# A decoder on eight cores: the time mix's weights and products put ahead of the context and the key groups

## The chip, the cores and the metric

The kernel runs on all 8 cores of one Trainium2 chip. Each core computes one row of the batch; the cores exchange nothing. The metric is the device time of the slowest core, in microseconds (us), median over several executions.

## The reference, cut to what matters

Two decoder layers on x of 100 tokens by 512 channels (one batch row), with a context of 722 tokens by 384 channels. All is float32.

```python
# layer 0                                   (layer 1: retention, cross attention of 16 heads of 64, quantised MLP)
h  = layernorm(layernorm(x)) * ln1_g + ln1_b          # the time mix
hp = shift(h)                                          # one token later
k  = (h * mix_k + hp * (1 - mix_k)) @ w_tk
v  = (h * mix_v + hp * (1 - mix_v)) @ w_tv
r  = sigmoid((h * mix_r + hp * (1 - mix_r)) @ w_tr)
x1 = layernorm(x) + r * wkv(time_decay, time_first, k, v)   # a scan over the 100 tokens, per channel
# channel mix: a second layernorm, w_ck (512x2048), relu squared, w_cv, gated by sigmoid(. @ w_cr)
# cross attention: K = ctx @ Wk + bk, V = ctx @ Wv (384x512 each), 16 heads of 32, 100 queries by 722 keys
# mixture of 8 experts, 512 -> 2048 -> 512 each
```

K and V of the context need nothing of x. So the kernel puts their products wherever TensorE would wait for the chain that goes through x.

## The kernel before

Every engine has its own list of instructions, in an order written out by hand, and waits on semaphores. A matrix product in float32 is two instructions (passes) of TensorE for each 128x128 tile of weights.

**The ring and the loads.** `stream()` lists all weight blocks in the order in which they are loaded (1 MB each, `Wk` and `Wv` 0.75 MB). They go into a ring of 7 places; `AT` gives a block's index, `places()` says whose place each block after the seventh takes, and `load_block` waits until that owner is free (`m.free`). All loads are issued by SyncE (SP). The first seven blocks have no such wait. The block after them, `w_cr`, takes the place of `w_tk`, then the MLP's blocks take those of `w_tv`, `w_tr` and `Wk`, then those of the MLP itself. `ctx_t`, the transposed context, comes in two halves of 361 or so columns (`ctx_load0`, `ctx_load1`).

**The time mix (`TimeMix`).** VectorE normalises x twice, with GpSimd computing the inverse deviation (L226), and signals `tm_norm`. TensorE turns the result (`to_channels`, L238); VectorE applies the gains (L349), forms the difference with the shifted tokens (L270) and the three mixes (L274), four instructions for each; these count up `tm_mixed`. TensorE then multiplies with `w_tk`, `w_tv` and `w_tr` (`linear_channels`, L251, 32 passes each), and counts up `tm_mm`. From k on a long chain runs between VectorE and ScalarE, the scan: copy of k (L357), scans and differences, exponentials and a logarithm on ScalarE (L320, L325, L328, L333), a reciprocal, and the product with r (L411), which signals `tm_ry`. `tensor_back` turns it back (L308). The scan is VectorE's and ScalarE's alone, TensorE has only the products of v and r to give to it.

**Keys and values (`KeysValues`, here `kv0`).** 14 groups: groups 0 to 7 are keys (6 passes of 128 weights by 361 or so columns, L822; 0 to 3 use the first half of the context and 4 to 7 the second), groups 8 to 13 are values (6 passes of 512 columns, L825). They go through three banks of PSUM in turn, so that group g waits until ScalarE has copied group g-3 out (L840 for keys, L847 for values). `kv0.tensor(pe, lo, hi)` and `kv0.scalar(act, lo, hi)` do groups lo to hi-1. In the kernel before, groups 0 and 1 lie around the first turn, 2 and 3 between the products of v and of r, 4 to 7 under the scan, 8 under the second norm, 9 under the mixing of the channel mix, and the rest later. ScalarE copies groups 0 and 1 before its first part of the scan, 2 and 3 between the logarithm (L325) and the second exponential (L328), and 4 to 7 after the last exponential.

**The channel mix (`ChannelMix`, `NarrowMLP`).** Norm, turn, mixes, then TensorE's first products straight from the ring (L260). ScalarE and VectorE split the later weight blocks in two parts (L469, L477) for the products at L492. After it come the first cross attention (L936 and on), the experts (L492 again), and the second layer.

**`keep_warm`** multiplies the identity by itself into a bank that nobody reads: n products, 2n passes of 128 columns (L232).

Of the kernel before, what the change touches and what calls it, by code (L numbers as in the profile page):

```python
# [25 lines left out]
KPARTS = (slice(0, KH + KH % 2), slice(KH + KH % 2, NKV))  # L26
# [24 lines left out]
def mlp_order(experts):  # L51

    n, lag = experts * NJ, 2 if experts == 1 else 3
    order = [(0, s) for s in range(lag)]
    for s in range(n):
        if s + lag < n:
            order.append((0, s + lag))
        order.append((1, s))
    return order


def stream():

    blocks = [("kv", "Wk")] + [("w", n) for n in ("w_tk", "w_tv", "w_tr")] + [("kv", "Wv")]
    mlp = [("w", ("L0", second, s)) for second, s in mlp_order(1)]
    blocks += mlp[:2] + [("w", "w_cr")] + mlp[2:]
    blocks += [("w", "Wq"), ("w", "Wo")]
    blocks += [("w", ("moe", second, s)) for second, s in mlp_order(E)]
    blocks += [("kv", "xWk0"), ("w", "rq"), ("w", "rk"), ("w", "rv")]
    blocks += [("kv", "xWk1"), ("kv", "xWv0"), ("kv", "xWv1")]  # L70
    blocks += [("w", "xWq0"), ("w", "xWq1"), ("w", "xWo0"), ("w", "xWo1")]
    for i in range(LAYERS):
        blocks += [("q", i), ("scale", i)]
    return blocks


STREAM = stream()
AT = {b: i for i, b in enumerate(STREAM)}

# [149 lines left out]
def keep_warm(m, pe, bank, n):  # L229

    for _ in range(n):
        pe.matmul(m.ps[:, bank, 0:P], m.ident[:, :], m.ident[:, :], start=True, stop=True)  # L232


def to_channels(m, pe, src, bank, chunks=KC):

    for k in range(chunks):
        last = pe.transpose(m.ps[:, bank, k * S:(k + 1) * S], src[:, k * P:(k + 1) * P], m.ident[0:S, 0:S])  # L238
    return last
# [6 lines left out]
def linear_channels(m, pe, b, src, bank):  # L246

    m.wait_block(pe, b)
    for c in range(KC):
        for k in range(KC):  # L250
            last = pe.matmul(m.ps[:, bank, c * S:(c + 1) * S], m.slot(b)[:, k, c * P:(c + 1) * P], src[:, k, :],  # L251
                             start=k == 0, stop=k == KC - 1)
    return last
# [23 lines left out]
class TimeMix:  # L277
# [11 lines left out]
    def tensor(self, pe, beside):  # L289
        m = self.m  # L290
        pe.wait_ge(m.sem("const_load"), 16)
        keep_warm(m, pe, 7, 7)
        beside(0)
        pe.wait_ge(m.sem("tm_norm"), 1)
        to_channels(m, pe, m.xn, 3).then_inc(m.sem("tm_turn"), 1)
        beside(1)
        for i, b in enumerate(self.blocks):
            if i == 2:
                beside(2)
            pe.wait_ge(m.sem("tm_mixed"), KC * (i + 1))  # L300
            linear_channels(m, pe, b, self.a[:, i], i).then_inc(m.sem("tm_mm"), 1)

# [1307 lines left out]
def build(nc, d):  # L1610
    with ExitStack() as ctx:
        m = Core(nc, ctx, d)
# [21 lines left out]
        tm = TimeMix(m, sb, mixes, state)  # L1634
        cmix = ChannelMix(m, sb, tm, NarrowMLP(m, "L0", 1, pairs, hidden, True, mixes[0][:, 1]))
        kv0 = KeysValues(m, "a", 32, [AT["kv", "Wk"]], [AT["kv", "Wv"]], kt0, vv0, True, (6, 5, 7))
# [11 lines left out]
        def heads_load(sp, i):  # L1648

            sp.dma_start(m.bo_row[:, :], d["bo"][i:i + 1].to_broadcast([S, C])).then_inc(m.sem(f"bo_load{i}"), 16)  # L1650

        with nc.Block() as block:

            @block.sync
            def _(sp):
                sp.dma_start(m.x[:, :], d["x"]).then_inc(m.sem("x_load"), 16)
                sp.dma_start(m.ident[:, :], d["ident"]).then_inc(m.sem("const_load"), 16)
                sp.dma_start(m.ctx_t[:, :, KPARTS[0]], d["ctx"][:, :, KPARTS[0]]).then_inc(m.sem("ctx_load0"), 16)
                m.load_block(sp, AT["kv", "Wk"])
                sp.dma_start(m.par[:, :], d["params"]).then_inc(m.sem("param_load"), 16)  # L1660
                m.load_block(sp, AT["w", "w_tk"])
                m.load_block(sp, AT["w", "w_tv"])
                m.load_block(sp, AT["w", "w_tr"])
                sp.dma_start(m.ctx_t[:, :, KPARTS[1]], d["ctx"][:, :, KPARTS[1]]).then_inc(m.sem("ctx_load1"), 16)
                for b in range(AT["kv", "Wv"], RING):
                    m.load_block(sp, b)
                after = AT["kv", "xWv1"]
                for b in range(RING, len(STREAM)):
                    m.load_block(sp, b)
                    if b == AT["w", "w_cr"] + 2:  # L1670
                        heads_load(sp, 0)
                        moe.sync(sp)
                        ret.sync(sp)
                    if b == after:
                        sp.wait_ge(m.sem("a_out_mm"), 1)
                        heads_load(sp, 1)
                        ffn.sync(sp)
                    if b == AT["scale", 1]:
                        ffn.sync_bias(sp)
                sp.wait_ge(m.sem("f_out"), 1)  # L1680
                sp.dma_start(d["out"], m.x[:, :]).then_inc(m.sem("store"), 16)
                sp.wait_ge(m.sem("store"), 16)

            @block.tensor
            def _(pe):
                tm.tensor(pe, lambda i: kv0.tensor(pe, *((0, 1), (1, 2), (2, 4))[i]))
                kv0.tensor(pe, 4, 8)
                tm.tensor_back(pe)
                kv0.tensor(pe, 8, 9)
                cmix.tensor(pe, lambda pe: kv0.tensor(pe, 9, 10))  # L1690
                kv0.tensor(pe, 10, N0 - 2)
                x0.tensor(pe, lambda i: kv0.tensor(pe, *((N0 - 2, N0 - 2), (N0 - 2, N0 - 1), (N0 - 1, N0))[i]))
                keep_warm(m, pe, 7, 12)
                moe.tensor(pe)
                pe.wait_ge(m.sem("moe_y"), E - 1)
                ret.tensor(pe, lambda pe, i: kv1.tensor(pe, CUTS[i], CUTS[i + 1]))

                def beside(i):

                    if i == 0:  # L1700
                        ffn.turn_factors(pe)
                        kv1.tensor(pe, N1 - 4, N1 - 2)
                        pe.wait_ge(m.sem("f_factor"), 2)
                    else:
                        kv1.tensor(pe, N1 - 2, N1)

                x1.tensor(pe, beside)
                ffn.tensor(pe)

            @block.scalar  # L1710
            def _(act):
                def beside_scans(i):

                    if i == 0:
                        act.wait_ge(m.sem("param_load"), 16)
                        kv0.scalar(act, 0, 2)
                    if i == 2:
                        kv0.scalar(act, 2, 4)
                    if i == 4:
                        kv0.scalar(act, 4, 8)  # L1720

                def beside_heads(i):

                    if i < 2:
                        kv0.scalar(act, N0 - 2 + i, N0 - 1 + i)

                tm.scalar(act, beside_scans)
                cmix.scalar(act, lambda: kv0.scalar(act, 8, 10))
                kv0.scalar(act, 10, N0 - 2)
                x0.scalar(act, lambda: moe.scalar_ahead(act), beside_heads)  # L1730
                moe.scalar(act)

                act.wait_ge(m.sem("moe_turn"), E * NJ)
                act.wait_ge(m.sem("moe_hg"), E * NJ)
                kv1.high(act, 0)
                act.wait_ge(m.sem("moe_h_low"), E * NJ)
                act.wait_ge(m.sem("moe_b_mm"), E * NJ - 1)
                kv1.high(act, 1)
                ret.scalar(act, lambda i: kv1.scalar(act, CUTS[i], CUTS[i + 1]))
                kv1.scalar(act, CUTS[2], kv1.done[0])  # L1740
                kv1.high(act, 2)
                kv1.scalar(act, kv1.done[0], kv1.done[1])
                kv1.high(act, 3)
                kv1.scalar(act, kv1.done[1], N1 - 4)
                x1.scalar(act, lambda: kv1.scalar(act, N1 - 4, N1 - 2), lambda i: kv1.scalar(act, N1 - 2, N1) if i == 0 else None)
                ffn.bias_high(act, (m.sem("b_kv_mm"), N1))
                ffn.scalar(act)
# [139 lines left out]
```

## Time and profile before

| | |
|---|---|
| median of 3 runs | 491.77 us (489.8 to 492.01) |
| profiled execution | 486.92 us, its slowest core's span 485.1 us |
| spans of the 8 cores | 481.6 to 485.1 us |
| busy share of the span | TensorE 94%, VectorE 68%, ScalarE 58%, GpSimd 36% |
| HBM read | 110.42 MB, 228 GB/s over the span |

Times in the trace are counted from the span's first instruction, and those below are of core 1, the slowest, if no other is named. TensorE's busy time is no measure of its speed: in the first 16 us the same passes last twice as long as later.

### The profile page before, as it was taken

What the parts mean: (1) busy time and instruction counts of PE and PEld (TensorE: products, weight loads), DVE (VectorE), ACT (ScalarE), POOL (GpSimd) and SP (SyncE); (2) the same over time, 40 slices, a digit from 0 to 9 for tenths busy, and PEclk for the clock granted to TensorE, in tenths of its full rate; (3) what the DMA queues carried; (4) which work ended last, traced back from release to release, by engine and by line L of the source; (5) the groups of instructions that cost most, each with busy time, mean ns of one, the idle gap of its engine ahead of it and who ended that gap; (6) DMA issues with size and microseconds to landing.
All of it is one profiled execution on the core that took longest, in us unless ns stands there. A gap on an engine that the chain in (4) does not pass through costs nothing.

```text
span 485.1 us, 6876 instructions; the slowest of 8 cores (481.6 to 485.1 us)
## 1 busy us (share of the span) xinstructions
PE 458.2 (94%) x2667; PEld 320.7 (66%) x2667; DVE 328.2 (68%) x424; ACT 281.2 (58%) x368; POOL 172.8 (36%) x71
## 2 busy tenths in 40 slices
PE   2899999999999999999999999998999999999996
PEld 2684475566777777777777777768898786664332
DVE  3478784599469898999899989883022125645754
ACT  0271772678379888988898889843143216631111
POOL 1000000820004465656575757500004123840880
PEclk9999999999999999999999999999999999999999
DMA  7995497070099999999999999999375206626220
GB/s 191 333 324 210 140 303 251 1 259 4 3 328 332 328 325 342 348 351 335 353 327 331 334 351 346 344 336 250 66 251 183 86 1 200 230 75 196 84 89 18
DMA packets 19532, 111.08 MB, mean 229 GB/s; under 512 B 2312, under 2 KB 3336, under 8 KB 7724
## 3 DMA queue, kind: packets, MB, share of 16 engines
q1 hardware_dynamic: 19500, 110.63, 68.7%
q8 instruction: 22, 0.36, 0.3%
q14 instruction: 10, 0.08, 0.1%
HBM read 110.42 MB, written 0.20 MB: 228 GB/s over the span
## 4 chain that ended last, share of the span: by engine, by line
PE 75%; DVE 8%; DMA 7%; ACT 4%; issue 3%; POOL 3%; SPq 0%; POOLq 0%; DVEq 0%; ACTq 0%
PE ps L492 35%; PE ps L825 7%; DMA ring<-in_kv 5%; PE ps L251 5%; PE ps L822 4%; PE ps L936 4%; PE ps L963 4%; PE ps L950 3%; PE ps L260 3%; PE ps L238 3%; PE ps L1183 2%; DMA ring<-in_qw 2%; PE ps L1562 2%; POOL ring L1490 1%; POOL ring L1493 1%
## 5 line engine op out<-in xcount | busy, mean ns | idle before, releaser
L477 DVE TENSOR_TENSOR pairs<-ring,pairs 128x2048 fp32r<-128x2048 f32 x67 | 160.5, 2403 | 17.9 <-ACT pairs L469 16.9
L469 ACT ACTIVATE pairs<-ring 128x2048 fp32r<-128x2048 f32 x70 | 133.6, 1913 | 7.3 <-PE ps L492 7.0
L632 POOL TENSOR_TENSOR hp<-hg,hp 128x400 fp32r<-128x400 f32 x29 | 82.6, 2848 | 79.0 <-ACT hp L566 79.0
L492 PE MATMUL ps<-pairs,hp 128*100 128x512 f32 x432 | 107.4, 398 | 0.6 <-DVE hp L574 0.5
L492 PE MATMUL ps<-pairs,xp 128*100 128x512 f32 x396 | 97.2, 394 | 0.0
L492 PEld LDWEIGHTS ps<-pairs,hp 128*100 128x100 f32 x432 | 68.3, 165 | 26.0 <-DVE hp L574 1.9
L492 PEld LDWEIGHTS ps<-pairs,xp 128*100 128x100 f32 x396 | 64.9, 164 | 26.4 <-issue 0.5
L226 POOL TENSOR_TENSOR rstd<-mv,power 100x1 f32<-100x1 f32 x11 | 6.1, 554 | 187.9 <-DVE mv L218 187.9
L1077 DVE TENSOR_SCALAR_CACHE_REDUCE pr<-ps 100x724 f32<-100x724 f32 (+1 forms) x32 | 27.9, 909 | 13.7 <-PE ps L936 13.7
L1490 POOL TENSOR_SCALAR ring<-ring 128x2048 f32<-128x2048 int32 x5 | 26.9, 5370 | 18.4 <-DMA ring<-in_qw 18.1
L541 ACT ACTIVATE hs<-ps 100x512 f32<-100x512 f32 x36 | 21.5, 598 | 13.6 <-PE ps L492 13.4
L1493 POOL TENSOR_TENSOR ring<-ring 128x2048 f32<-128x2048 f32 x5 | 22.8, 4556 | 12.2 <-DMA ring<-in_scales 11.8
L936 PE MATMUL ps<-kt,qh 64*100 64x361 f32 (+2 forms) x128 | 23.4, 483 | 2.0 <-DVE pr L1077 1.3
L1562 PE MATMUL ps<-ring,xt 128*100 128x512 f32 x48 | 22.1, 602 | 3.4 <-ACT xt L1580 1.6
L1033 ACT ACTIVATE pr<-pr,nmax 100x722 f32<-100x722 f32 x16 | 14.3, 894 | 18.6 <-DVE pr L1077 18.6
L847 ACT ACTIVATE vv<-ps 128x512 f32<-128x512 f32 (+1 forms) x18 | 10.6, 592 | 24.5 <-PE ps L825 24.5
L1020 ACT ACTIVATE pt<-ps 128x500 f32<-128x500 f32 (+1 forms) x40 | 17.6, 482 | 7.8 <-PE ps L950 7.8
L963 PEld LDWEIGHTS ps<-pt,vv 128*32 128x32 f32 (+1 forms) x384 | 16.7, 123 | 7.9 <-ACT pt L1020 7.2
L251 PE MATMUL ps<-xt,ring 128*128 128x100 f32 x160 | 18.5, 276 | 3.5 <-ACT xt L1396 1.8
L822 PE MATMUL ps<-ctx_t,ring 128*128 128x362 f32 (+1 forms) x48 | 17.2, 512 | 4.8 <-DMA ring<-in_kv 4.8
L963 PE MATMUL ps<-pt,vv 128*32 128x100 f32 (+1 forms) x384 | 19.7, 251 | 1.5 <-ACT pt L1020 1.4
L251 PEld LDWEIGHTS ps<-xt,ring 128*128 128x128 f32 x160 | 18.1, 192 | 4.3 <-issue 2.2
(202 smaller groups left out, 669.2 us busy)
## 6 DMA issues: line engine op xcount, KB each, us to landing
ring<-in_w SPq DMA_DIRECT2D x85, 1024.0 KB, 11.3
ring<-in_qw SPq DMA_DIRECT2D x6, 1024.0 KB, 8.8
ring<-in_scales SPq DMA_DIRECT2D x24, 256.0 KB
ring<-in_kv SPq DMA_DIRECT2D x6, 768.0 KB, 13.5
lb<-in_lora_b SPq DMA_DIRECT2D x4, 384.0 KB, 14.9
ctx_t<-in_ctx SPq DMA_DIRECT2D x1, 543.0 KB, 7.7
ctx_t<-in_ctx SPq DMA_DIRECT2D x1, 540.0 KB, 17.4
bo_row<-in_bo SPq DMA_DIRECT2D x2, 200.0 KB
```

Source lines behind the costliest of these rows:

```text
L251: last = pe.matmul(m.ps[:, bank, c * S:(c + 1) * S], m.slot(b)[:, k, c * P:(c + 1) * P], src[:, k, :], start=k == 0, stop=k == KC - 1)
L469: ins = act.activation(self.pair(i)[:, 0, part], m.slot(self.raw[i])[:, part], ACT.Copy)
L477: eng.tensor_tensor(self.pair(i)[:, 1], m.slot(self.raw[i]), self.pair(i)[:, 0].bitcast(F32), ALU.subtract).then_inc(self.split(i)[0], 1)
L492: last = pe.matmul(self.m.ps[0:S, bank, :], src[:, a, k, :], w[:, b, k, :], start=start and k == 0 and a == b, stop=stop and k == KC - 1 a ...
L632: pool.tensor_tensor(self.hp[:, t % 2, 1], self.hg[:, t % 2], self.hp[:, t % 2, 0].bitcast(F32), ALU.subtract).then_inc(self.sem("h_low"), 1)
L822: last = pe.matmul(m.ps[:, bank, 0:part.stop - part.start], w[pw][:, k, c * P:(c + 1) * P], ctx[pc][:, k, part], start=first, stop=final)
L825: last = pe.matmul(m.ps[0:self.rows(j), bank, :], ctx[pc][:, k, j * P:j * P + self.rows(j)], w[pw][:, k, :], start=first, stop=final)
L936: last = pe.matmul(self.scores(j)[:, n, 0:part.stop - part.start], self.qh[rows, p, :], self.kv.kt[rows, c, part], start=True, stop=True)
L963: last = pe.matmul(m.ps[r:r + D, self.value_bank(p), c * S:(c + 1) * S], self.kv.vv[:, k, self.head(p, j), :], self.pt[:, j * KVC + k, :], ...
L1077: dve.tensor_scalar(to, self.scores(j), least, None, op, ALU.min, accum_out=self.nmax(p, j)).then_inc(self.sem("scores"), 1)
L1490: own(pool.tensor_scalar(q, q.bitcast(I32), 7.5, None, ALU.subtract))
L1562: last = pe.matmul(self.bank(i), m.xt[:, k, :], m.slot(self.q[i])[:, k, :], start=False, stop=k == KC - 1)
```

## The change

Three things are reordered, all in the first part of the kernel. No product, copy or load is added or left out, apart from 13 more identity products (`keep_warm` 7 becomes 8, and a new burst of 12 stands between the turn and the first product of the time mix).

- Loads: `params`, `w_tk` and `w_tv` are issued ahead of the first half of the context and `Wk`. `Wk` moves from first to fourth in the stream.
- TensorE: the time mix's products of k and v come before any key group. Groups 0 and 1 lie before the product of r, 2 to 5 under the scan, 6 and 7 after `tensor_back`, 8 and 9 under the channel mix's mixing.
- ScalarE: groups 0 and 1 are copied where 2 and 3 were (between L325 and L328), and 2 to 7 after the last exponential.

```diff
 def stream():
-    blocks = [("kv", "Wk")] + [("w", n) for n in ("w_tk", "w_tv", "w_tr")] + [("kv", "Wv")]
+    blocks = [("w", n) for n in ("w_tk", "w_tv", "w_tr")] + [("kv", "Wk"), ("kv", "Wv")]
...
     def tensor(self, pe, beside):
         m = self.m
         pe.wait_ge(m.sem("const_load"), 16)
-        keep_warm(m, pe, 7, 7)
-        beside(0)
+        keep_warm(m, pe, 7, 8)
         pe.wait_ge(m.sem("tm_norm"), 1)
         to_channels(m, pe, m.xn, 3).then_inc(m.sem("tm_turn"), 1)
-        beside(1)
+        keep_warm(m, pe, 7, 12)
         for i, b in enumerate(self.blocks):
             if i == 2:
-                beside(2)
+                beside()
...
                 sp.dma_start(m.ident[:, :], d["ident"]).then_inc(m.sem("const_load"), 16)
-                sp.dma_start(m.ctx_t[:, :, KPARTS[0]], d["ctx"][:, :, KPARTS[0]]).then_inc(m.sem("ctx_load0"), 16)
-                m.load_block(sp, AT["kv", "Wk"])
                 sp.dma_start(m.par[:, :], d["params"]).then_inc(m.sem("param_load"), 16)
                 m.load_block(sp, AT["w", "w_tk"])
                 m.load_block(sp, AT["w", "w_tv"])
+                sp.dma_start(m.ctx_t[:, :, KPARTS[0]], d["ctx"][:, :, KPARTS[0]]).then_inc(m.sem("ctx_load0"), 16)
+                m.load_block(sp, AT["kv", "Wk"])
                 m.load_block(sp, AT["w", "w_tr"])
...
-                tm.tensor(pe, lambda i: kv0.tensor(pe, *((0, 1), (1, 2), (2, 4))[i]))
-                kv0.tensor(pe, 4, 8)
+                tm.tensor(pe, lambda: kv0.tensor(pe, 0, 2))
+                kv0.tensor(pe, 2, 6)
                 tm.tensor_back(pe)
-                kv0.tensor(pe, 8, 9)
-                cmix.tensor(pe, lambda pe: kv0.tensor(pe, 9, 10))
+                kv0.tensor(pe, 6, 8)
+                cmix.tensor(pe, lambda pe: kv0.tensor(pe, 8, 10))
...
                 def beside_scans(i):
-                    if i == 0:
-                        act.wait_ge(m.sem("param_load"), 16)
+                    if i == 2:
                         kv0.scalar(act, 0, 2)
-                    if i == 2:
-                        kv0.scalar(act, 2, 4)
                     if i == 4:
-                        kv0.scalar(act, 4, 8)
+                        kv0.scalar(act, 2, 8)
```

## Rows read from the trace of the kernel before

**Rows 1.** Chain that ended last, core 1, first 50 us: start, length, what.

```profile
2.32 9.91 DMA ring<-in_kv
...
12.37 3.90 PE ps L822 x6
...
19.71 3.83 PE ps L251 x32
...
23.56 0.59 DVE tm_k L357
...
41.93 0.66 PE ps L308 x4
...
45.70 0.57 PE ps L238 x4
...
49.27 7.11 PE ps L260 x16
```

**Rows 2.** Spans of the cores: span, TensorE's granted clock.

```profile
core 1: 485.1 us, clock 0.999
...
core 6: 481.6 us, clock 0.998
```

**Rows 3.** Timeline of core 1: start, length, engine, line, operation, count, idle before.

```profile
4.21 3.35 PE L232 MATMUL ps<-ident 128*128 128x128 f32 x14 [4.21 <-DMA ident<-in_ident]
...
8.19 0.55 DVE L220 TENSOR_SCALAR xn<-u,mv,rstd 100x512 f32<-100x512 f32 x1 [0.67 <-POOL rstd L226]
...
16.46 2.02 PE L822 MATMUL ps<-ctx_t,ring 128*128 128x362 f32 x6
...
34.16 7.45 PE L822 MATMUL ps<-ctx_t,ring 128*128 128x360 f32 x24
...
42.41 2.74 PE L825 MATMUL ps<-ring,ctx_t 128*128 128x512 f32 x6
```

**Rows 4.** TensorE's timeline of core 1, 128 to 134 us: a burst of 12 identity products.

```profile
130.64 2.84 PE L232 MATMUL ps<-ident 128*128 128x128 f32 x24
```

**Rows 5.** TensorE's timeline of core 6, 9 to 18 us.

```profile
9.92 3.96 PE L822 MATMUL ps<-ctx_t,ring 128*128 128x362 f32 x6 [2.79 <-DMA ring<-in_kv]
13.67 0.87 PE L238 MATMUL ps<-ident,xn 100*128 100x100 f32 x4
14.34 2.69 PE L822 MATMUL ps<-ctx_t,ring 128*128 128x362 f32 x6
17.64 0.58 PE L251 MATMUL ps<-tm_a,ring 128*128 128x100 f32 x3 [0.60 <-DVE tm_a L274]
```

**Rows 6.** Windows from the start, core 1: busy times, then PEclk, DMA share, GB/s.

```profile
0.00:9.05 9.05, 3.35 (x14) 3.06 (x14) 3.75 (x14) 0.00 (x0) 1.39 (x7) 1.00 0.64 159
...
0.00:16.50 16.50, 7.48 (x25) 5.53 (x26) 3.75 (x14) 0.14 (x1) 1.39 (x7) 1.00 0.80 232
```

**Rows 7.** Timeline of ScalarE and VectorE in the scan, core 1.

```profile
24.17 1.18 ACT L317 ACTIVATE tm_a<-tm_k,par 128x100 f32<-128x100 f32 x4 [5.10 <-DVE tm_k L357]
...
27.10 0.87 ACT L320 ACTIVATE wkv_t<-wkv_t 128x800 f32<-128x800 f32 x1 [1.75 <-DVEq L368]
...
28.38 1.28 ACT L325 ACT_TABLE_LOAD   x1
29.68 0.54 ACT L325 ACTIVATE wkv_q<-wkv_q 128x404 f32<-128x404 f32 x1
...
32.69 0.87 ACT L328 ACTIVATE wkv_t<-wkv_t 128x800 f32<-128x800 f32 x1
...
34.35 0.58 DVE L394 TENSOR_TENSOR wkv_t<-wkv_t,tm_v 128x400 f32<-128x400 f32 x1
```

**Rows 8.** DMA issues of core 1 from 41 to 50 us: KB, us to landing.

```profile
ring<-in_w SPq DMA_DIRECT2D x1, 1024.0 KB, 6.0
```

**Rows 9.** ScalarE's timeline in the channel mix, core 1.

```profile
54.73 1.92 ACT L469 ACTIVATE pairs<-ring 128x2048 fp32r<-128x2048 f32 x1
```

**Rows 10.** Waits of the load queue: who waited for whom, us, times, longest.

```profile
SPq L191 <- PE ps L1183: 32.2, 1, 32.2
```

## The prediction

> **What bounds the kernel now.** I read the page first: TensorE is busy 94% of the span, so the kernel is a row of TensorE work with a few holes, and an edit pays only by closing holes or by moving work into them. The diff touches the first 50 us only, so I then read the chain that ended last, from its start to the channel mix [rows 1]. The reader is to see that it begins with 9.9 us of waiting for `Wk`, then goes through key group 0 (12.37), which the time mix does not need, then the turn and the mixes to the product of k at 19.71, and from k at 23.56 through the scan to `tensor_back` at 41.93. Between the last two TensorE only fills time with keys. So the first part ends 49.27 - 19.71 = 29.6 us after the product of k starts, and that start is set by a transfer and a product that have nothing to do with it.
>
> **The first step, when the product of k starts.** It needs three things.
> - The mixes. The normed x is ready at 8.19 + 0.55 = 8.74 [rows 3], so the turn can start at 8.8 instead of behind group 0 (16.1). TensorE is free then: the first burst, 14 passes in 3.35 us from 4.21 on [rows 3], gets two more, 0.5 us, and ends at 8.0. Turns at TensorE's lower pace last 0.87 us [rows 5], to 9.7. In the kernel before the mixes of k followed the turn by 3.1 us (turn over at 16.6, product at 19.71 [rows 1]; the gains and mixes are VectorE's and do not change). That gives 12.8.
> - The weights. Ahead of and with `w_tk` lie x, the identity, the parameters and 1.05 MB: 1.43 MB. The kernel before had moved 159 GB/s x 9.05 us = 1.44 MB by 9.05 [rows 6]. From there to 16.5 it moved 0.32 MB per us (3.83 MB by 16.5). A block lands later than its last byte by that count: up to `Wk` it is 1.61 MB, reached near 9.6, and `Wk` landed at 2.32 + 9.91 = 12.2 [rows 1], so 2.6 us. `w_tk` lands by 11.6 and `w_tv` (1.05 MB) 3.3 us later. Not late.
> - The new burst, 24 passes, which stands in front of the product in TensorE's order. At full pace such a burst takes 2.84 us [rows 4]; at the pace of the first one (14 in 3.35 us, 0.22 each after the tail [rows 3]) 5.3 us. From 9.5 on that ends at 12.2 or 14.8. So the product of k starts between 12.8 and 14.8, and the clock decides where.
>
> The clock column prints 1.00 there, but the passes tell the level: group 0 took 3.90 us on core 1 and group 1 2.02 us [rows 1, 3], that is 1.2 and then 2.4 GHz. Core 1 rose about 3.7 us into its stretch from 12.37. Core 6 worked from 9.92 and still had part of group 1 at the low level, 2.69 us [rows 5], so it rose 5 to 6 us in. The new stretch begins with the turn at 8.8. With core 1's delay it rises at 12.5: 13 passes slow, 11 fast, the burst ends at 13.7. With core 6's delay the burst is slow to its end, 14.8. The slowest of eight cores counts, so I take 14.1, nearer to the late ones. The start moves from 19.71 to 14.1: **5.6 us gained**, bounds 4.9 and 6.9.
>
> A rule would give another number: the Trainium skill, "TensorE: Matmul & The Clock Gate", section "Wait — 56ns, not 53.3ns?", has 107 ns for a 128-column matmul at the low clock. By it the whole burst would last 2.6 us, end at 12.1, and hide behind the mixes. The rows' 0.22 us per pass [rows 3] is twice that, and I go by the rows.
>
> **The scan, as long as before.** From the product of k to the product of r TensorE does what it did (k, v, two key groups, r), and ScalarE's copies of the two groups stand where those of groups 2 and 3 stood. The second exponential ends at 32.69 + 0.87 = 33.56 and is first needed at 34.35 [rows 7]: 0.8 us of slack, kept. One thing is new. ScalarE's first activation was a key copy, far ahead; now it is L317, and the table load falls there, on the scan's side branch. L317 starts at 24.17 and takes 1.18 [rows 7]; with 1.28 for the load, the price of the one before L325 [rows 7], it ends at 26.6, and L320 begins at 27.10. It hides by 0.5 us. Were that cover gone, it would cost its 1.3. The product of v needs `w_tv` at 14.1 + 3.8 = 17.9, after it landed. Groups 0 and 1 need `Wk`: 3.82 MB, and 232 GB/s x 16.5 us = 3.83 MB [rows 6], so it lands at 16.5 + 2.6 = 19.1; the groups are due at 14.1 + 7.4 = 21.5 (k takes 3.8 [rows 1], and v as many passes). Under the scan go four key groups, as before (7.45 us [rows 3]), through the banks in the same rhythm. So `tensor_back` too moves by 5.6. **Cost 0**, from 0 to 1.3.
>
> The Trainium skill, "ScalarE: Activation LUTs", section "What ACT_TABLE_LOAD costs", has 1283 ns for the load and 1380 ns of drain, 2.66 us for a switch. By it L317 would end at 28.0 and the scan lose 0.9 us. The trace has the 1.28 but L325 starting 1.30 after the load began [rows 7], so I leave the drain out.
>
> **After the scan, work comes back.** Two key groups that lay ahead of the product of k must now go somewhere. Before, one value group (2.74 us) lay between `tensor_back` and the second turn at 45.70, and the turn waited for VectorE [rows 1, 3]. Now two key groups lie there, 2 x 1.83 from the 7.45 for four: from 42.41 to 46.07 in the old count. The turn is late by 0.4. Then two value groups instead of one precede the channel mix's products: turn 0.4, groups 2 x 2.58 (2.74 less the tail): 51.6 instead of 49.27. **2.4 us given back**, 0.4 of it at the turn and 2.0 behind it. This is certain unless TensorE would have waited anyway; it had 0.4 us of idle there. Behind the products of the channel mix nothing was waiting for less: ScalarE's copies of groups 8 and 9 end with the groups, and its weight splits then start 0.7 us after TensorE's products instead of 1.4 us.
>
> **The loads behind.** The block that takes `Wk`'s place waits for group 7, now behind `tensor_back`: 46.2 in the old count. The same block took 6.0 us to land [rows 8], 52.2, and is split at 54.73 [rows 9], now 2 us later. No wait. SP has nothing else queued behind it that is due sooner.
>
> **Does it last to the end?** The loads for the experts wait for the end of the attention (SP waited 32.2 us on L1183 [rows 10]), so they move with TensorE. And the cores show it: core 6 started its product of k at 17.64, 2.1 us ahead of core 1 [rows 1, 5], and its span is 3.5 us shorter [rows 2]. A lead is kept.
>
> **The sum.** 5.6 - 0 - 2.4 = 3.2 us. The profiled execution is 486.9 (span 485.1), so 483.7 (span 481.9). The runs' median lies 4.9 above the profiled one; I take the 3.2 off it: 491.8 - 3.2 = **488.6**, 0.65% faster. A measurement of this kernel can tell about 0.5%, 2.5 us, from no change, so this is near the edge.
>
> **Rivals.**
> - *The burst hides.* The clock rises within the first burst or the turn. For it: nothing forbids it, and the mixes come only at 12.8. Against: the first burst's 3.35 us [rows 3] left both core 1 and core 6 slow in group 0 [rows 1, 5]. Gain 6.9 - 2.4 = 4.5: 487.3. By the skill's 107 ns it would come out like this too.
> - *The clock comes late.* The burst is slow to its end and the products of k and v begin slow; turns show 0.87 against 0.57 [rows 1, 5], a factor of 1.5, so k's 3.8 us would cost up to 1.9 more. Gain 4.9 - 2.4 - (0 to 1.9) = 0.6 to 2.5: about 490.3. With the table load on the chain, the same place.
> - *The lead is lost later.* Eight cores reading the same stream may be held at the experts by HBM, not by TensorE. Then 491.8, no change. Against it: core 6.
> - *Slower: ScalarE held by groups 0 and 1.* Their copies stand ahead of the second exponential, so a late `Wk` stops the scan. In the old count the two groups began at 27.1, behind k and v, and L328 ended at 33.56 [rows 7], 6.5 later, groups, a copy and the table load included. So `Wk` + 6.5 must not pass 14.1 + (34.35 - 19.71) = 28.7: it decides from 22.2 on, and the change is a loss from 25.4 on. A landing of 28.5 would give 494.9. My count says 19.1.
>
> **How the numbers follow.** Forecast 0.50 (gain 2.5 to 4.2; 487.6 to 489.3), burst hidden 0.15, clock late 0.16, lead lost 0.13, slower 0.06. Faster by over 0.5%: 0.45 + 0.15 and a little of the third, 0.61. Within: 0.33. Slower: 0.06. Range 486.6 to 491.3: it leaves out the slower case, most of the lost lead, and the far end of the hidden burst.
>
> **What would show it.** Right: the product of k (L251) first at 13.7 to 14.8, a burst of 24 in front of it at mixed pace, `tensor_back` near 36.3, the second turn behind TensorE's own work, L260 near 46. Wrong: L251 waiting for `ring<-in_w`, L840 waiting for TensorE before L328, a table load between L317 and L320, L260 early and the end not.

## The result: 0.9% faster

The changed kernel takes 486.21 us in the median of 5 runs (485.67 to 487.64), the kernel before 491.77. The medians lie 5.6 us apart; the text goes by the ratio, which comes with an interval: 0.9909, 95% [0.9893, 0.9925], that is 4.5 us less (3.7 to 5.3), against 3.2 forecast. One execution of the kernel before, of 553.76 us, is a disturbed one and is left out of the ratio. A second comparison, below, gave 0.9917 [0.9890, 0.9944].

The profiled executions alone would have said the opposite. These are spans of three of the changed kernel's eight cores; the longest of all, core 6, is longer than core 1 of [rows 2].

```profile
core 5: 480.8 us, clock 0.998
core 6: 485.8 us, clock 0.992
core 7: 482.7 us, clock 0.995
```

So the two traces are read stage by stage, not by their ends. The answer to [rows 1, 3] is TensorE's timeline of core 6 of the changed kernel (start, length, line, count):

```profile
4.73 3.79 PE L232 MATMUL ps<-ident 128*128 128x128 f32 x16 [4.73 <-DMA ident<-in_ident]
8.69 0.93 PE L238 MATMUL ps<-ident,xn 100*128 100x100 f32 x4 [0.18 <-DVE xn L220]
9.42 3.55 PE L232 MATMUL ps<-ident 128*128 128x128 f32 x24
...
12.80 7.30 PE L251 MATMUL ps<-tm_a,ring 128*128 128x100 f32 x64
19.94 3.84 PE L821 MATMUL ps<-ctx_t,ring 128*128 128x362 f32 x12
23.62 3.71 PE L251 MATMUL ps<-tm_a,ring 128*128 128x100 f32 x32
27.16 7.47 PE L821 MATMUL ps<-ctx_t,ring 128*128 128x362 f32 x24
34.93 0.65 PE L307 MATMUL ps<-ident,tm_a 128*100 128x128 f32 x4 [0.29 <-DVE tm_a L410]
35.41 3.80 PE L821 MATMUL ps<-ctx_t,ring 128*128 128x360 f32 x12
39.05 0.51 PE L238 MATMUL ps<-ident,xn 100*128 100x100 f32 x4
39.39 5.34 PE L824 MATMUL ps<-ring,ctx_t 128*128 128x512 f32 x12
44.57 7.03 PE L260 MATMUL ps<-ring,tm_a 128*100 128x512 f32 x16
```

(Lines behind 290 are one lower than before.) From the turn on TensorE has next to no hole up to the channel mix: the rows without a bracket waited for nothing. The start of the product of k (L251) differs by core, and the burst in front of it (L232 x24) says why. It lasts 2.87 us on the four cores where the clock was already up, 3.55 on core 6, 4.2 and 4.4 on cores 1 and 2, and 4.74 on core 7, the latest of the eight:

```profile
4.36 3.78 PE L232 MATMUL ps<-ident 128*128 128x128 f32 x16 [4.36 <-DMA ident<-in_ident]
8.95 0.93 PE L238 MATMUL ps<-ident,xn 100*128 100x100 f32 x4 [0.81 <-DVE xn L220]
9.67 4.74 PE L232 MATMUL ps<-ident 128*128 128x128 f32 x24
14.24 3.94 PE L251 MATMUL ps<-tm_a,ring 128*128 128x100 f32 x34
```

ScalarE's timeline of core 6 answers to [rows 7]. The table load that the forecast put on the side branch, behind the wait for k, runs at 0.72 us, ahead of that wait. The work around the second exponential is as before (L327 ends at 26.56, and VectorE's next instruction on its result starts at 27.36).

```profile
0.72 1.28 ACT L316 ACT_TABLE_LOAD   x1 [0.72 <-PEq L1875]
17.18 1.18 ACT L316 ACTIVATE tm_a<-tm_k,par 128x100 f32<-128x100 f32 x4 [15.17 <-DVE tm_k L356]
20.11 0.87 ACT L319 ACTIVATE wkv_t<-wkv_t 128x800 f32<-128x800 f32 x1 [1.75 <-DVEq L367]
...
23.13 1.25 ACT L839 ACTIVATE kt<-ps,par 128x362 f32<-128x362 f32 x2
24.40 1.28 ACT L327 ACT_TABLE_LOAD   x1
25.69 0.87 ACT L327 ACTIVATE wkv_t<-wkv_t 128x800 f32<-128x800 f32 x1
```

The same places read on all eight cores, median and slowest, in us:

| start, or end where it says so | before | changed | difference of medians |
|---|---|---|---|
| first product of k (L251) | 19.2, 19.8 | 12.9, 14.2 | -6.3 |
| `tensor_back` | 41.4, 42.0 | 35.1, 36.4 | -6.3 |
| second turn | 45.2, 45.8 | 39.2, 40.5 | -6.0 |
| channel mix's products (L260) | 48.8, 49.4 | 44.8, 46.0 | -4.0 |
| end of the first attention | 130.3, 130.9 | 126.2, 127.4 | -4.1 |
| last product of the experts, end | 326.0, 326.4 | 322.5, 324.9 | -3.4 |
| `xWk1` split by ScalarE, end | 330.3, 331.4 | 328.3, 329.1 | -2.0 |
| its successor `xWv0` split, end | 352.7, 353.8 | 351.6, 354.6 | -1.1 |

(`xWk1` and `xWv0` are weight blocks of the second layer's cross attention, which ScalarE splits in two parts.) The lead is whole for 80 us, up to the end of the first attention. Some 0.7 us of it are gone at the experts' last product, and most of what is lost is lost right behind it, at the split of `xWk1`. There the chain of the kernel before ran like this (core 1):

```profile
314.40 15.40 DMA ring<-in_kv
...
329.91 1.49 ACT kv_high L785
...
334.44 7.39 PE ps L251 x64
```

and that of the changed kernel like this (core 6):

```profile
310.41 17.09 DMA ring<-in_kv
...
327.60 1.49 ACT kv_high L784
...
332.13 10.42 PE ps L251 x64
```

Between these two cores the load of `xWk1` is issued 4.0 us earlier and lands only 2.3 us earlier, behind other loads in the queue. Then the retention's first products (64 passes) take 10.4 instead of 7.4 us. Windows over that stretch, of core 6 and core 1 of the changed kernel (busy TensorE, its clock, DMA share, GB/s), say why:

```profile
332.20:342.50 10.30, 10.30 (x65) 0.69 0.70 144
332.20:342.50 10.30, 10.30 (x71) 1.00 0.77 165
```

Core 6 had idled 3.5 us before these products and came to them at the clock's low level; core 1 idled 2.3 us and did not. On four other cores, behind 2.0 to 2.9 us of idle time, the clock fell within these products; each of them lost 1.6 us, core 6 3.0. It is a matter of the single execution, as the repeats show.

### The profile page after: what moved, and what is told of

Read it like the earlier page. It is cut to its first block, busy times and chain, and to the rows that moved or that the text cites. A ratio compares the mean times of both kernels' runs of the same rounds, so it can differ in the third digit from the quotient of the medians.

```text
span 485.8 us, 6925 instructions; the slowest of 8 cores (480.8 to 485.8 us)
## 1 busy us (share of the span) xinstructions
PE 462.9 (95%) x2693; PEld 327.5 (67%) x2693; DVE 327.3 (67%) x424; ACT 281.4 (58%) x368; POOL 172.6 (36%) x71
## 4 chain that ended last, share of the span: by engine, by line
PE 75%; DMA 8%; DVE 6%; ACT 5%; issue 3%; POOL 3%; POOLq 0%; DVEq 0%; ACTq 0%
PE ps L491 31%; PE ps L824 8%; PE ps L251 5%; PE ps L821 4%; PE ps L935 4%; PE ps L962 4%; DMA ring<-in_kv 4%; DMA ring<-in_w 3%; PE ps L949 3%; PE ps L1561 3%; PE ps L260 3%; PE ps L238 3%; PE ps L1182 2%; ACT pairs L468 1%; PE ps L232 1%
## 5 line engine op out<-in xcount | busy, mean ns | idle before, releaser
L540 ACT ACTIVATE hs<-ps 100x512 f32<-100x512 f32 x36 | 21.4, 596 | 12.9 <-PE ps L491 12.3
L251 PE MATMUL ps<-xt,ring 128*128 128x100 f32 x160 | 21.6, 303 | 5.1 <-ACT xt L1395 3.5
L846 ACT ACTIVATE vv<-ps 128x512 f32<-128x512 f32 (+1 forms) x18 | 10.7, 592 | 25.8 <-PE ps L824 25.8
L251 PEld LDWEIGHTS ps<-xt,ring 128*128 128x128 f32 x160 | 21.1, 218 | 6.0 <-ACT xt L1395 3.8
L232 PE MATMUL ps<-ident 128*128 128x128 f32 x112 | 16.8, 310 | 4.7 <-DMA ident<-in_ident 4.7
L962 PE MATMUL ps<-pt,vv 128*32 128x100 f32 (+1 forms) x384 | 19.7, 251 | 1.5 <-ACT pt L1019 1.4
```

Of the source, the lines that this page charges most:

```text
L962: last = pe.matmul(m.ps[r:r + D, self.value_bank(p), c * S:(c + 1) * S], self.kv.vv[:, k, self.head(p, j), :], self.pt[:, j * KVC + k, :], ...
```

## The experiments

Each was timed against the kernel before on the same chip; ratios are to it. That kernel's median was 489.17 us beside `a_again`, `b_again`, `loads_only` and `order_only`, 489.31 beside `no_burst`, `late_start`, `warm_wait` and `split_later`, and 489.04 beside `long_first`, `before_split_later` and `long_first_split_later`.

### Both kernels again

> The changed kernel once more, nothing edited. Theory (the first part's gain of 4 us is carried to the end, less what the waits at the end of the experts take): 0.9% faster than the kernel before, and in the profile the channel mix's first product (L260) near 45. Rival (the gain is lost at the experts' loads, and the measured 0.9% came from disturbed runs of the kernel before): within 0.3% of it. Also looked for: whether TensorE's clock is lower again around 331 to 335 us, which cost four cores 1.6 us and one 3.0 us in the first profile.

> The kernel before once more, nothing edited: the ratio is 1.000 within 0.2% and shows what the comparison can tell. Theory: its medians of 491.8 lie above its profiled 486.9 because in most executions TensorE's clock falls while it waits at the end of the experts, as on cores of the changed kernel; then this profile, if it is a slower one, shows products at half pace near 333 us. Rival: the difference lies in the first 20 us, where the time to the product of k varies by core.

Measured: the changed kernel 484.47 us, ratio 0.9917 [0.9890, 0.9944]; the kernel before 489.20 us, ratio 1.0002 [0.9979, 1.0026]. The gain is real. In the second pair of profiles L260 starts at 44.5 (median) and 45.7 (slowest) against 49.1 and 49.7, and this time the lead is kept to the end: the last product of the experts 322.1 against 326.2, `xWk1` split at 326.9 against 331.2, median span 480.5 against 484.9. No core of the changed kernel had a low clock in the retention, but two of the kernel before did (1.6 us on each). So this happens to both kernels, and both theories on the spread of the kernel before hold a part: the start of its product of k ranged by core over 2.2 us in one profile and 2.4 in the other, and the clock at the retention cost some cores 1.6 more. Neither explains all of the 4.9 us by which the first three runs' median lay above the first profile; that stays open.

### The two halves of the change

`loads_only` is the kernel before with its loads in the new order, `order_only` the changed kernel with them in the old:

```diff
 loads_only (order_only is the reverse, on the changed kernel)
-    ctx_t first half, Wk, params, w_tk, w_tv
+    params, w_tk, w_tv, ctx_t first half, Wk
     w_tr, ctx_t second half, Wv, ...
```

> Only the loads reordered, TensorE's and ScalarE's order as before. Theory: Wk lands at 19.1 instead of 12.2, group 0 still stands ahead of the turn, so the product of k moves from 19.7 to 26.6: 7 us slower, 498.5 (+1.4%). Rival (the loads are the gain by themselves, because w_tk and w_tv come early): no slower than the kernel before.

Measured: 495.0 us, ratio 1.0141 [1.0110, 1.0173], 6.9 us slower (5.4 to 8.5). The chain of core 4, the slowest:

```profile
3.74 14.41 DMA ring<-in_kv
...
18.28 3.96 PE ps L822 x6
...
26.00 3.83 PE ps L251 x32
```

`Wk` landed at 18.2 and the product of k started at 26.0 (median of the cores 26.0, latest 26.2), near the 19.1 and 26.6 forecast.

> The changed order of TensorE and ScalarE with the loads as in the kernel before. Theory: w_tk has 2.77 MB up to its end and lands near 15.8, w_tv near 19, so the product of k starts at 15.8 instead of about 13 to 14: 2 to 3 us slower than the changed kernel, still 1 to 2 us faster than the kernel before (489.5 to 490.5). Rival (the loads don't matter, the burst already ends late): same as the changed kernel, 486 to 487.

Measured: 489.05 us, ratio 1.0001 [0.9972, 1.0031]. The whole gain is gone, where the theory had left 1 to 2 us of it. TensorE's timeline of core 6 shows what it had missed:

```profile
8.74 2.87 PE L232 MATMUL ps<-ident 128*128 128x128 f32 x24
15.14 10.35 PE L251 MATMUL ps<-tm_a,ring 128*128 128x100 f32 x64 [3.53 <-DVE tm_a L274]
```

The product of k starts at 15.1 instead of 12.8. That is near the 15.8 forecast, but for another reason: the chain of this core has it wait for `params`, which land at 11.7, and then for the mixes. So the parameters, 0.1 MB queued behind the 1.3 MB of the context's first half and `Wk`, set the start, and not `w_tk`. But TensorE has then idled 3.5 us, its clock has fallen, and k and v take 10.4 us instead of 7.4. Four of the eight cores lose 1.6 to 3.0 us this way, a fifth 0.4. In the median core L260 still starts 1.1 us earlier than in the kernel before (47.7 against 48.8), on the slowest 0.6 later (49.9 against 49.4), and the time, which is the slowest core's, shows no gain. Neither half gains by itself: the order needs the loads early, and the loads need the order.

### The burst in front of the product of k

```diff
 no_burst
         to_channels(m, pe, m.xn, 3).then_inc(m.sem("tm_turn"), 1)
-        keep_warm(m, pe, 7, 12)
 late_start
-        keep_warm(m, pe, 7, 12)
+        keep_warm(m, pe, 7, 36)
 long_first
-        keep_warm(m, pe, 7, 8)
+        keep_warm(m, pe, 7, 10)
```

> The changed kernel without the new burst of 12 between the turn and the product of k. Theory (the burst costs little itself and keeps the clock up for the products): the product of k starts with the mixes at 12.2 to 12.8 on every core, but on cores whose clock is still low, or falls in the idle 3 us, the products of k and v run at half pace, 1.5 times as long, up to 3.5 us later at the end of v; on the slowest core 1 to 3 us worse than the changed kernel, ratio to the kernel before about 0.995. Rival (the burst only stands in the way, its end is later than the mixes by up to 1.4 us): 0.5 to 1 us better than the changed kernel, ratio 0.990.

Measured: 488.59 us, ratio 0.9982 [0.9958, 1.0005]. The product of k does start earlier (12.5 median, 13.2 slowest). But on all eight cores TensorE has then waited 3.09 us, the 64 passes of k and v take 9.4 to 10.7 us instead of 7.3 to 7.4, and k ends later than in the changed kernel (copy of k at 19.2 in the median instead of 16.8). Core 5:

```profile
8.73 0.93 PE L238 MATMUL ps<-ident,xn 100*128 100x100 f32 x4 [0.81 <-DVE xn L220]
12.75 10.54 PE L251 MATMUL ps<-tm_a,ring 128*128 128x100 f32 x64 [3.09 <-DVE tm_a L274]
```

The burst that computes nothing is worth 3.6 us against the first result and 3.2 against the second, give or take 1.4, most of the gain; the theory had 1 to 3. In the traces L260 comes 2.3 to 2.8 us later, so the upper part of the 3.6 may be noise.

> The changed kernel with a burst of 36 instead of 12, 48 passes more at 0.111 us, so that the product of k starts 5.3 us later, near 18 us, with nothing else changed. Theory (a microsecond at the start is a microsecond at the end): 5.3 us slower than the changed kernel, so 1 us slower than the kernel before, ratio 1.002, and L260 near 50. Rival (part of a shift is swallowed by the load that ScalarE waits for at the end of the experts): under 4 us slower than the changed kernel, ratio below 0.999.

Measured: 490.44 us, ratio 1.0019 [1.0003, 1.0036]. Core 5:

```profile
9.59 9.60 PE L232 MATMUL ps<-ident 128*128 128x128 f32 x72
19.03 7.17 PE L251 MATMUL ps<-tm_a,ring 128*128 128x100 f32 x63
```

The product of k starts 5.3 us later in the median (18.2 against 12.9), L260 at 49.9, and the ratio moves by 0.0110 against the first result and 0.0102 against the second, 5.4 and 5.0 us. A shift of 5.3 us in the first part is carried to the end within the error of about 1 us; the rival, which had under 4, is out.

> The changed kernel with a first burst of 10 instead of 8, 4 passes more, 0.85 us, in front of the wait for the normed x, where TensorE idles from 8.1 to 8.7. Theory (the start of the product of k is set by when the clock rises, and the longer first burst makes it rise near 8 on more cores, five of eight before): the turn is not later by more than 0.2 us, the slowest core's product of k starts at 13 instead of 14.2; 0.5 to 1 us faster than the changed kernel, ratio 0.990. Rival (the rise is a matter of chance by core): no change, or 0.2 us slower by the turn.

Measured: 485.20 us, ratio 0.9911 [0.9889, 0.9933]. In its profile the clock rises by 10.7 us on every core, and the slowest product of k starts at 13.2 instead of 14.2, L260 at 45.0 instead of 46.0, so the step works as the theory says. But the time does not tell it from the changed kernel: 1 us is 0.2%, half the width of the interval, so what it gains stays open.

That the rise is chance alone, the rival, is not borne out: with a first burst of 16 passes (the changed kernel twice, `warm_wait`, `split_later`) the second burst began at the low clock on 17 of 32 cores and the latest product of k started at 14.0 to 14.7. With 20 passes (this run and `long_first_split_later`) all 16 cores had the high clock by 10.7 us and the latest started at 13.2 and 12.7.

One thing was not tried: a burst in the kernel before, up to its wait for `Wk`. Its group 0 took 3.90 us and group 1 2.02 [rows 1, 3], so the clock alone might give up to 1.9 us there (an estimate from these two rows). It can't give the 5.6 us by which the product of k came earlier on the slowest core.

### The wait at the end of the experts

```diff
 warm_wait (in Retention.tensor)
         between(pe, 1)
+        keep_warm(m, pe, 0, 12)
         pe.wait_ge(m.sem("ret_xt"), 1)
 split_later (ScalarE's list; before_split_later: the same edit on the kernel before)
-                kv1.high(act, 1)
-                ret.scalar(act, lambda i: kv1.scalar(act, CUTS[i], CUTS[i + 1]))
+                def beside_retention(i):
+                    kv1.scalar(act, CUTS[i], CUTS[i + 1])
+                    if i == 1:
+                        kv1.high(act, 1)
+                ret.scalar(act, beside_retention)
```

> The changed kernel with 12 more identity products ahead of TensorE's wait for the retention's input (24 passes, 2.7 us, in a wait of 2 to 3.5 us). Theory (idle time there lets the clock fall in some executions, 1.6 or 3 us each time): the clock stays up on all cores, and the median is up to 1 us lower than the changed kernel's with a narrower spread; ratio to the kernel before 0.989. Rival (the clock there makes no difference to the slowest core): no change, or 0.3 us slower where the wait was short.

Measured: 484.64 us, ratio 0.9910 [0.9888, 0.9933]. The clock stayed up on all cores there, but it did too in the second profile of the unedited kernel, and the ratio is the changed kernel's. Inconclusive: an effect under 1 us would not show.

> The changed kernel with one more move, at the end of the experts: ScalarE splits the second layer's second key block (xWk1) after it has copied the retention's input, instead of before. Theory (at this place the end waits for a load that nothing needs yet: ScalarE stands 6 to 7 us in front of xWk1 and holds the retention's input): the retention's first product comes 2.6 to 3 us earlier, TensorE idles under 2 us there, the clock does not fall; 3 to 4 us faster than the changed kernel, ratio to the kernel before about 0.984. Rival (the retention's own weights, behind the same queue of loads, land no earlier): no change.

Measured: 481.71 us, ratio 0.9857 [0.9833, 0.9881], by the ratios 2.5 and 2.9 us below the changed kernel's two results, somewhat less than the 3 to 4 expected. The chain of core 0 has no load in it from 295 us to the retention:

```profile
319.68 3.02 PE ps L491 x12
322.70 4.42 PE ps L821 x27
327.12 0.34 PE ps L238 x4
327.47 1.52 PE ps L821 x9
328.99 7.12 PE ps L251 x64
```

TensorE goes from the experts' last product through keys to the turn and to the retention without a hole. On cores 1 and 2 of this kernel the clock was low at another place: the experts' last 12 passes took 4.6 us there instead of 3.0, behind waits for ScalarE and VectorE in turn.

> The kernel before with only the move of the split of xWk1 behind the copy of the retention's input. Theory (the wait there is a place of its own, independent of the first part, and wider the further TensorE is ahead of the loads): the move alone gains 2 to 3.5 us, slightly less than on the changed kernel (where it gained 2.9 against it); ratio 0.993 to 0.996. Rival (the wait exists only because the first part was made shorter): no change.

Measured: 485.74 us, ratio 0.9929 [0.9906, 0.9953], 3.5 us less (2.3 to 4.6): the wait is a place of its own, in both kernels. That it is wider behind a shorter first part is not shown, as the two gains agree within their intervals.

> The changed kernel with both: the first burst of 10 and the later split of xWk1. Theory (two separate places, gains add): ratio to the kernel before 0.984 to 0.986, no clock fall between 330 and 345. Rival (the end of the experts is bound by the loads, so that a further lead in front of it is lost): the same as the later split alone.

Measured: 481.73 us, ratio 0.9840 [0.9816, 0.9863], the best of all: 7.8 us below the kernel before, by the ratios 3.4 and 3.8 below the changed one's two results. No clock fell between 330 and 345 us. Against the later split alone, 0.9857, the difference is inside the intervals.

## Why the prediction was right, and where its sizes were off

**The start of the product of k** was the step on which all hung. Forecast for the slowest core 14.1, measured 14.2 and 14.0 in the two profiles; bounds 12.8 to 14.8, measured 12.3 to 14.2 over all cores. On the slow cores it came as worked out: in the first profile the clock rose between 12.4 and 13.6 us on cores 1, 2 and 7, against 12.5 or later in the forecast, and the end of the burst set the start.

On the other five the picture was wrong. The forecast let the stretch that counts begin with the turn at 8.8. But on four cores the clock was up by 8.9 us, before the turn or with it, and on core 6 from 10.9. A turn then takes 0.56 us and not 0.87, and on the four cores the product waited for the mixes, to 12.4 to 13.0. The reason given against the rival "the burst hides" was that the first burst had left group 0 slow; but in the kernel before 2.8 us of idle time (core 6) and 4.8 us (core 1) lay between that burst and group 0, and here at most 1.1 lie between it and the turn. So the rival was true of half of the cores. That some cores stayed slow, and set the latest start, is partly luck: with four passes more none did (`long_first`).

What the forecast read wrongly was the worth of the burst: it was booked as a thing that stands in front of the product, 24 passes to be got out of the way. `no_burst` shows that without it most of k and v runs at 1.2 GHz and 3 to 4 us are lost.

The Trainium skill, "TensorE: Matmul & The Clock Gate", section "Wait — 56ns, not 53.3ns?", has 107 ns for a 128-column matmul at the low clock, in a page that measures bf16. The float32 passes of the first burst here, 16 in 3.79 us, start about 0.21 us apart, twice that, and the measurement stands.

**The weights** were not late: in both profiles L251 waited for the mixes or for nothing, and never for `w_tk`.

**The scan** cost 0, but not by the working given: the table load that was to hide by 0.5 us behind the wait for k ran at 0.72 us, at the start of the program. The other load, ahead of L327, begins at 24.40, right behind the copies that end at 24.38, and L327 follows at 25.69. So there is no room for the drain that the Trainium skill, "ScalarE: Activation LUTs", section "What ACT_TABLE_LOAD costs", adds for a switch to another set. `tensor_back` starts 22.2 us after the product of k in both kernels.

**Given back** 2.4, of it 0.4 at the turn and 2.0 behind it: measured 2.3, of it 0.35 (4.12 instead of 3.77 from `tensor_back` to the turn) and 1.94 (5.52 instead of 3.58 from there to L260).

**At the channel mix** the forecast had 3.2. Measured on the slowest core 3.4 and 4.0, in the median 4.0 and 4.7. The mis-sized term is the first one, and on the side of the kernel before: its row was 19.71, one core in one execution, and in the second profile its slowest core starts at 20.15. The other side of the sum was right. That term was forecast at 5.6 us; on the slowest core it was 5.6 in the first pair of profiles and 6.2 in the second, in the median 6.3 and 7.0. Both results, 4.5 and 4.1 us, fit with 3.4 to 4.7 within their intervals.

**The time.** The measured median, 486.21 us, lies 0.4 below the stated range (486.6 to 491.3); the ratio applied to 491.77 gives 487.3, inside it. That is also the number of the rival "the burst hides", so the time alone does not tell the two apart. The traces do: that rival has the product of k at 12.8, and on the slowest core it came at 14.2 and 14.0.

**Does it last.** Yes: `late_start` carries 5.0 to 5.4 of 5.3 us, give or take 1. The argument given for it, the span of one core that started early, was weaker than it looked, since in the first profile of the changed kernel the core with the longest span (6) was one of the early ones at L260. The rival "lead lost later" did not decide but is a real mechanism, for one execution: at the end of the experts 2 of 4 us were lost in the first pair of profiles and none in the second.

**Slower by a late `Wk`** did not happen, but the margin was thin. `Wk` landed at 18.2 to 19.8 us in the first profile (forecast 19.1), and group 0 began at 19.7 to 21.4. On seven cores TensorE went from v to group 0 without a wait. On core 0, whose product of k started earliest (12.38), it waited 0.18 us for `Wk`:

```profile
3.72 16.09 DMA ring<-in_kv
...
19.95 3.89 PE ps L821 x12
```

## What to carry to other kernels

Put first in the queue of loads what the longest chain through several engines needs, and move to behind it the work that only fills time; but count what comes back where the filler now lies: here 2.3 of the 2.4 us forecast came back, since TensorE had next to no holes left there. Where TensorE would idle in front of a product on the path, as it did for 3.09 us here, try covering the wait with work that costs nothing, and count its worth by the passes behind it that would run at the lower clock, not by its own length. A program of eight cores in one profiled execution can hide 1% either way, so compare stage by stage, over all cores, and twice.

## What the runs showed of the hardware

An idle stretch of TensorE that looks harmless can be followed by a lower clock for what comes next. A wait of 3.09 us (`no_burst`) made the 64 passes behind it last 9.4 to 10.7 us instead of 7.3 or 7.4 on all eight cores, and one of 3.53 (`order_only`, core 6) made them last 10.4. Shorter waits decide nothing by their length. At the retention the clock fell behind waits of 2.0 to 3.5 us on five of eight cores in one execution of the changed kernel, and on none in the other, where one core waited 2.6. In the kernel before it fell on none in one profile and on two in the other, behind 1.6 and 2.5. On the same core and place the outcome changes from one execution to the next. On core 6 the granted clock was then 0.69 over the stretch, a mean of the two levels. And of two bursts at the start that differ by four passes (`long_first` against the changed kernel) the longer had every core at the high level by 10.7 us, the shorter only by 13.6.
